# Twenty ranges of 32 edge tiles instead of sixteen of 34, and a message stage that works through two ranges and 24 gathered chunks at a time

**Trace summary.** The page is one execution under the profiler, slowest core; times in us unless marked ns, Lnnn a source line. Parts: engine busy times, 40 slices in busy tenths (PEclk is TensorE's granted clock), DMA queues, the critical chain, the costliest instruction groups (busy, mean ns, idle before and its releaser), DMA issues.

```text
span 3062.3 us, 53171 instructions
## 1 busy us (share of the span) xinstructions
PE 2555.6 (83%) x17714; PEld 2009.4 (66%) x17715; DVE 1732.9 (57%) x5040; ACT 932.6 (30%) x2523; POOL 1742.1 (57%) x1739
## 2 busy tenths in 40 slices
PE   1745677899999995999996689888889998988886
PEld 0114556777778884888885467666666676666665
DVE  7889998988877775000005544444444444444446
ACT  6404032555667774000001122222222222222220
POOL 2860522444555650755550577777777777777771
PEclk9995579999999998989997898999999899999998
DMA  8112111223233443645552322222222222222222
GB/s 315 34 33 94 30 47 47 100 105 136 102 144 145 154 172 106 217 181 218 217 212 74 89 74 74 77 77 77 77 77 78 77 66 70 77 77 77 78 77 59
DMA packets 120008, 324.35 MB, mean 106 GB/s; under 512 B 42594, under 2 KB 79303, under 8 KB 113335
## 3 DMA queue, kind: packets, MB, share of 16 engines
q0 software_dynamic: 57616, 96.07, 12.1%
q10 hardware_dynamic: 6624, 147.72, 12.0%
q1 hardware_dynamic: 55593, 78.37, 7.7%
HBM read 200.50 MB, written 121.53 MB: 105 GB/s over the span
## 4 chain that ended last, share of the span: by engine, by line
PE 34%; POOL 28%; DVE 20%; issue 12%; DMA 3%; ACT 2%; DVEq 1%; POOLq 0%; SPq 0%; ACTq 0%
POOL rows L594 27%; PE ps_feat L857 11%; PE ps_node L857 11%; DVE region_c L1621 8%; DVE region_c L1616 3%; PE ps_pre L845 3%; PE ps_extra L845 2%; POOL region_b L641 1%; PE ps_turn L845 1%; DMA rows<-table,idx 1%; DVE rows L1465 1%; ACT rows L1054 1%; PE ps_pre L958 1%; PE ps_sum L965 1%; DVE region_c L1269 1%
## 5 line engine op out<-in xcount | busy, mean ns | idle before, releaser
L594 POOL DMA_INDIRECT rows<-table,idx x1088 | 1048.6, 964 | 605.3 <-issue 325.5
L616 POOL DMA_INDIRECT permuted<-edge_rows_of,slot_of_edge x544 | 552.1, 1015 | 554.8 <-ACT region_a L1123 406.6
L1621 DVE TENSOR_SCALAR region_c<-iota_key,region_c 128x196 bf16<-128x196 f16 (+1 forms) x2432 | 516.0, 291 | 0.0
L857 PE MATMUL ps_node<-region_a,region_b 128*128 128x256 bf16 x3528 | 451.6, 273 | 1.8 <-ACT region_b L1085 1.8
L1603 DVE TENSOR_TENSOR rows<-rows,ps_pre 128x512 f32<-128x512 f32 x256 | 175.7, 686 | 483.8 <-DMA rows<-table,idx 299.9
L857 PE MATMUL ps_feat<-region_a,region_b 128*128 128x256 bf16 x3528 | 449.3, 274 | 0.0
L1175 ACT ACTIVATE rows<-rows 128x512 f32<-128x512 f32 x256 | 161.3, 630 | 794.9 <-DVE rows L1603 794.9
L857 PEld LDWEIGHTS ps_node<-region_a,region_b 128*128 128x128 bf16 x3528 | 343.8, 98 | 51.1 <-ACT region_b L1085 2.0
L857 PEld LDWEIGHTS ps_feat<-region_a,region_b 128*128 128x128 bf16 x3528 | 345.1, 99 | 47.6
L958 PE MATMUL ps_pre<-edge_w,region_a 128*128 128x512 f32 x512 | 300.5, 672 | 62.0 <-DMA region_a<-attr_t_in 62.0
L965 PE MATMUL ps_sum<-onehot,rows 128*128 128x64 f32 x2048 | 286.7, 286 | 26.8 <-ACT rows L1175 26.8
(11 more groups left out here) (246 smaller groups left out, 3246.8 us busy)
## 6 DMA issues: line engine op xcount, KB each, us to landing
counts<-region_a ACTq DMA_DIRECT2D x24, 3136.0 KB
region_a<-counts ACTq DMA_DIRECT2D x22, 3136.0 KB
rows<-table,idx POOLq DMA_INDIRECT x1088, 2.5
region_a<-attr_t_in SPq DMA_DIRECT2D x64, 256.0 KB
permuted<-region_b SPq DMA_DIRECT2D x17, 833.0 KB, 23.3
region_a<-permuted SPq DMA_DIRECT2D x17, 833.0 KB, 4.7
edge_rows_of<-edge_cols_in POOLq DMA_DIRECT2D x16, 578.0 KB, 4.5
permuted<-edge_rows_of,slot_of_edge POOLq DMA_INDIRECT x544
```

The lines of the kernel that those rows point to most:

```text
L594: nc.gpsimd.indirect_dma_start(rows[:, s, j * D:(j + 1) * D], None, tables[n], bass.IndirectOffsetOnAxis(ap=idx[:, h, k:k + 1], axis=0),). ...
L616: nc.gpsimd.indirect_dma_start(permuted, bass.IndirectOffsetOnAxis(ap=slot_of_edge[:, r * RT + k:r * RT + k + 1], axis=0), edge_rows_of[:, ...
L857: ins = mm(strip_bank(buf), parts[:, h, k], counts[buf][:, h], start=(h == 0 and k == 0), stop=(h == SB - 1 and k == PARTS - 1), skip_grou ...
L1621: ins = v.tensor_scalar(hot_key[:, u % 2, j, 0:n], iota_key[:, 0:n], visit_keys[:, at:at + 1], None, ALU.is_equal)
```

**Starting point.**

| | before |
|---|---|
| median of three runs | 3064.25 us |
| lowest, highest | 3063.87, 3080.15 us |
| profiled execution | 3064.12 us |
| its span | 3062.3 us |
| mean granted TensorE clock | 0.916 |
| busy share of the span: TensorE matmul, weight load | 83%, 66% |
| VectorE, ScalarE, GpSimd | 57%, 30%, 57% |
| chain that ended last: TensorE, GpSimd, VectorE, issue | 34%, 28%, 20%, 12% |

**Computes.**

```python
edge_index = jnp.stack([src, dst])
h = jnp.maximum(_layernorm(x, axis=-1), 0.0)
x = x + _L0_gnn_ref(h, edge_index, L0_gnn_W1, L0_gnn_b1, L0_gnn_W2, L0_gnn_b2)   # two graph convolutions
h = jnp.maximum(_layernorm(x, axis=-1), 0.0)
x = x + _L1_gnn_ref(h, edge_index, edge_attr_32, L1_gnn_W1, L1_gnn_b1, L1_gnn_W2, L1_gnn_b2)
...
def _L1_gnn_ref(x, edge_ids, edge_attr, W1, b1, W2, b2):
    row, col = (edge_ids[0], edge_ids[1])
    msg = jnp.concatenate((x[row], edge_attr), axis=1)
    msg = jax.nn.relu(msg @ W1 + b1)
    sums = jax.ops.segment_sum(msg, col, num_segments=n)
    cnt = jax.ops.segment_sum(jnp.ones((msg.shape[0],), msg.dtype), col, num_segments=n)
    agg = sums / jnp.maximum(cnt, 1.0)[:, None]
    out = jnp.concatenate((x, agg), axis=1)
    return jax.nn.relu(out @ W2 + b2)
```

**Patch.** There are 20 ranges of 32 tiles, 640 tiles in all, so that 928 tiles instead of 1024 are gathered in the message stage. A step of the message loop covers two ranges (28 units) and 24 chunks in 30 places; the last step has 16 chunks. Source indices of all gathered tiles are loaded once ahead of the stage, GpSimd's gathers stand in a row without a loop, and two further waits hold them back; attributes are loaded as soon as their place is free; a third PSUM bank takes block products, while the sums of the chunks keep one bank instead of two. ScalarE, not VectorE, copies the attributes of a unit. Of the scatters 13 ranges stand beside the building of the counts and 7 beside their second use (10 and 6 before). The sizes of the visits in the count stage are the same before and after.

```diff
-RANGES = 16
-RT = 34
+RANGES = 20
+RT = 32
-TILE_GROUPS = [(0, 10), (10, 20), (20, 30), (30, RT)]
+TILE_GROUPS = [(0, 8), (8, 16), (16, 24), (24, RT)]
-PACED = (10, 6)
+PAIRS = RANGES // 2
+PAIR_UNITS = 2 * DU
+PAIR_TURNS = 3
+PAIR_CHUNKS = PAIR_TURNS * SLOTS
+LAST_CHUNKS = (TURNS - FIRST_TURN) * SLOTS - (PAIRS - 1) * PAIR_CHUNKS
+MESSAGE_CHUNKS = (PAIRS - 1) * PAIR_CHUNKS + LAST_CHUNKS
+PAIR_STEPS = PAIR_UNITS + 2
+PREPARED_AT = (5, DU + 8)
+PACED = (13, 7)
...
+                def load_pair(k, turns, last):
+                    for i in range(turns):
+                        for h in range(2):
+                            sp.wait_ge(rows_added, k * PAIR_CHUNKS + (i * SLOTS + HALF * h + HALF + 2))
+                            load_attributes(k * PAIR_TURNS + (i + 1), h)
+                            if (i, h) == (1, 0) and not last:
+                                sp.wait_ge(B["source"], k * PAIR_UNITS + (DU + 1))
+                                load_blocks(k + 1, 0)
+                    if not last:
+                        sp.wait_ge(B["source"], k * PAIR_UNITS + (PAIR_UNITS + 1))
+                        load_blocks(k + 1, 1)
...
+            def gather_messages():
+                e = msg_pass
+                pool.wait_ge(message_rows_loaded, 16)
+                for c in range(MESSAGE_CHUNKS):
+                    s = c % SLOTS
+                    for j in range(TC):
+                        if j == 0:
+                            pool.wait_ge(e["added"], c + 1)
+                            pool.sem_inc(held["pool"])
+                        if j == 1 and c >= 6:
+                            pool.wait_ge(rows_added, c - 3)
+                            pool.sem_inc(held["pool"])
+                        if j == 2 and c >= 6:
+                            pool.wait_ge(pre_ready, c - 4)
+                            pool.sem_inc(held["pool"])
+                        nc.gpsimd.indirect_dma_start(
+                            rows[:, s, j * D:(j + 1) * D], None, tables[2],
+                            bass.IndirectOffsetOnAxis(ap=message_rows[:, c * TC + j:c * TC + j + 1], axis=0),
+                        ).then_inc(e["gathered"][s], 16)
...
-                gather(msg_pass, 2, 0, 2 * RANGES)
+                gather_messages()
...
-                banks = [ps_node, ps_feat]
+                banks = [ps_node, ps_feat, ps_sum[1]]
...
-                        products_of(k, c)
-                        if c < DU:
-                            spread(k, c)
-                        if c:
-                            sums_of(k, c - 1)
-                        if 1 <= c <= DU:
-                            block_products(k, c - 1)
-                        if 2 <= c:
-                            block_sums(k, c - 2)
-                    sums_of(k, 2 * SLOTS - 1)
+                def pair_of(k, chunks, last):
+                    for u in range(PAIR_STEPS):
+                        c = chunk_of(u, chunks)
+                        if c is not None and (not last or c + 2 < chunks):
+                            products_of(k, c + 2)
+                        if u < PAIR_UNITS:
+                            spread(k, u)
+                        if c is not None:
+                            sums_of(k, c)
+                        if 1 <= u <= PAIR_UNITS:
+                            block_products(k, u - 1)
+                        if 2 <= u:
+                            block_sums(k, u - 2)
...
+                def stage_attr(k, u):
+                    b0, n = unit_tiles(u % DU)
+                    if u % DU == 0:
+                        act.wait_ge(B[f"landed_{u // DU}"], k * 16 + 16)
+                    nc.scalar.activation(unit_attr[u % 2][:, 0:n * DE].rearrange("p (b c) -> p b c", c=DE),
+                                         landed[u // DU][:, b0:b0 + n, 0:DE].bitcast(F32), ACT.Copy).then_inc(B["staged"], 1)
...
+                def pair_of(k, chunks, last):
+                    for u in range(PAIR_STEPS):
+                        c = chunk_of(u, chunks)
+                        if c is not None and (not last or c + 1 < chunks):
+                            message(k, c + 1)
+                        if u + 1 < PAIR_UNITS:
+                            stage_attr(k, u + 1)
+                        elif u + 1 == PAIR_UNITS and not last:
+                            stage_attr(k + 1, 0)
+                        if u < PAIR_UNITS:
+                            take_attr(k, u)
+                        if 1 <= u <= PAIR_UNITS:
+                            block_message(k, u - 1)
...
-                    v.tensor_copy(block_attr.rearrange("p (b c) -> p b c", c=DE), landed[:, :, 0:DE].bitcast(F32))
...
+                def pair_of(k, chunks, last):
+                    added = 0
+                    for u in range(PAIR_STEPS):
+                        c = chunk_of(u, chunks)
+                        if u == DU + 2:
+                            add_range(k, 0, added)
+                        if u < PAIR_UNITS:
+                            source(k, u)
+                        if c is not None and (not last or c + 1 < chunks):
+                            hot(k, c + 1)
+                        if 1 <= u <= PAIR_UNITS:
+                            target(k, u - 1)
+                        if c is not None:
+                            if c % SLOTS == 0:
+                                _, bases = nc.values_load_multi_w_load_instructions(
+                                    chunk_window[0:1, 0, bass.ds(k * PAIR_CHUNKS + (FIRST_TURN * SLOTS + c), SLOTS)],
+                                    engines=[mybir.EngineType.DVE], min_val=0, max_val=NP - P)
+                            add(k, c, bases[c % SLOTS])
+                            added = c + 1
+                            if not last or c + 2 < chunks:
+                                products_in(k, c + 2)
+                        if u == PREPARED_AT[0]:
+                            prepare(k, 1)
+                        if u == PREPARED_AT[1] and not last:
+                            dve.wait_ge(B["target"], k * PAIR_UNITS + DU)
+                            prepare(k + 1, 0)
+                    add_range(k, 1, added)
...
```

More of the change, by code:

```diff
@@ L90 @@
 assert SEG % BANKS == 0
-assert DT % (SLOTS * TC) == 0 and TURNS - FIRST_TURN == 2 * RANGES and sum(UNIT_TILES) == SB and RT % 2 == 0
+assert DT % (SLOTS * TC) == 0 and LAST_CHUNKS == 2 * SLOTS and RANGES % 2 == 0 and DU % 2 == 0 and sum(UNIT_TILES) == SB and RT % 2 == 0
 assert DT * P >= RANGE_ROWS
-assert all((b - a) * SB <= 512 for a, b in TILE_GROUPS) and RT * P < OWN_EDGE and RANGES % RANK_BATCH == 0 and DU == 2 * SLOTS - 2
+assert all((b - a) * SB <= 512 for a, b in TILE_GROUPS) and RT * P < OWN_EDGE and RANGES % RANK_BATCH == 0
 assert sum(PACED) == RANGES and P % UNIT == 0
@@ L176, in build @@
         attr = carve(SLOTS * P).rearrange("p (s d) -> p s d", s=SLOTS)
-        block_attr = carve(SB * DE)
-        landed = carve(SB * ROW_WORDS, I32).rearrange("p (b c) -> p b c", c=ROW_WORDS)
+        landed = [carve(SB * ROW_WORDS, I32).rearrange("p (b c) -> p b c", c=ROW_WORDS) for _ in range(2)]
         block_lo_i = carve(SB, I32)
-        block_dst = carve(SB)
-        block_lo = carve((SB + 1) // 2, BF16)
+        block_dst = [carve(SB) for _ in range(2)]
+        block_lo = [carve((SB + 1) // 2, BF16) for _ in range(2)]
+        unit_attr = [carve(max(UNIT_TILES) * DE) for _ in range(2)]
+        message_rows = carve(NT - DT, I32)
         parts = region_b[:].bitcast(BF16).rearrange("p (h k d) -> p h k d", h=NB, k=PARTS)
@@ L298, in build @@
         x_loaded = sem("x_loaded")
+        message_rows_loaded = sem("message_rows_loaded")
         rows_reduced = sem("rows_reduced")
@@ L368, in build @@
         msgs_ready = sem("msgs_ready")
-        B = {k: sem(f"block_{k}") for k in ("landed", "prepared", "turned", "spread", "attr", "source", "pre",
+        B = {k: sem(f"block_{k}") for k in ("landed_0", "landed_1", "staged", "prepared", "turned", "spread", "attr", "source", "pre",
                                             "msgs", "target", "summed", "added")}
@@ L397, in unit_tiles, with chunk_of @@
             return first, UNIT_TILES[u]
+        def chunk_of(u, chunks):
+            c = u * chunks // PAIR_STEPS
+            return c if (u + 1) * chunks // PAIR_STEPS > c else None
         SEARCHES = [range(q * SB // 4, (q + 1) * SB // 4) for q in range(4)]
@@ L473, in store_table, with load_blocks @@
                                  ).then_inc(tab_stored[g % 2], 16)
-            def load_blocks(k):
-                sp.dma_start(landed, permuted[bass.ds(k * RANGE_ROWS, RANGE_ROWS), :].rearrange("(p b) c -> p b c", p=P)
-                             ).then_inc(B["landed"], 16)
+            def load_blocks(k, j):
+                sp.dma_start(landed[j], permuted[bass.ds(k * (2 * RANGE_ROWS) + j * RANGE_ROWS, RANGE_ROWS), :].rearrange("(p b) c -> p b c", p=P)
+                             ).then_inc(B[f"landed_{j}"], 16)
```

(177 more changed lines are left out.)

3 lines of the change are left out of this document (1 added, 2 removed).

**Outcome.** The edit saved 2.4% of the run time.

The kernel takes 2994.7 us (median of 8 runs, 2989.6 to 2996.1) against 3065.3 us before, measured beside it: a ratio of 0.976, 95% interval 0.975 to 0.978, 70.6 us less. The profiled execution has a span of 2997.2 us, 65.1 us less than before.

What follows compares the result with a forecast made beforehand. The prediction took GpSimd's gathers to bound the message stage before and TensorE, by a little, after. It summed 3064 us - 89 us for the stage + 15 us for the setup = 2990 us, range 2945 to 3055 us.

Steps and rivals of the forecast that it cites:

- The gathers: Message stage, GpSimd: 928 gathers instead of 1024 at 1.264 us each, 1173 us instead of 1294 us, 121 us less.
- TensorE was to take over by a little: Message stage: TensorE's work for 232 chunks and 280 units, 1209 us at clock 0.95, exceeds the gathers' 1173 us.
- 85 to 90 us forecast: Message stage: expected to take 1205 to 1210 us after the change, saving 85 to 90 us.
- The clock was to rise from 0.91 to 0.95: Message stage: TensorE's granted clock rises with early attributes, cutting its work from 1262 to 1209 us.
- The row that the 0.95 was taken from: Profile of the kernel before, from 1100 us on: TensorE called nearly always busy, its clock 0.95.
- The setup, 15 us: Early ranking on VectorE: four more range scans at 3.63 us, 14.5 us, taken as 15 us more.
- The rival: Message stage: clock stays 0.91, TensorE idle a tenth, stage 1418 us, kernel 3203 us; chance of slower by over 0.5%: 0.12.
- the 89 us written down: Message stage: the saving entered in the forecast sum, 3064 - 89 + 15 = 2990 us.

**Why the prediction came out right, and which steps did not.**

The time came out as forecast, 2994.7 us for 2990 us, and the main cause is the one forecast: 96 gathers fewer, at 1.27 us each, on GpSimd, the engine that set the pace of the message stage. The new steps with sixteen ranges and all 1024 gathers left in took 3069.2 us against 3067.4 us before, a ratio of 1.0007, so the new order of the steps by itself makes nothing shorter. That the sum came within 5 us is partly luck: it let the wrong engine end the stage, and parts that were off by 4 to 30 us made up for one another.

- The gathers: 121 us less was forecast, and the trace has 108 us less from the clear of the sums by target, with which the stage begins, to the last gather. The step was right; its size was off because one gather took 1.280 us after the change and not 1.264 us, 0.016 x 928 = 15 us in all. GpSimd was not held up for it: its instruction itself has a mean of 975 ns for 959 ns. The longer ones stand beside one operation of VectorE, the one-hot matrices of a unit's targets (L1854), of which there are more now: from 1970 to 2450 us the 126 gathers that overlap it take 1.03 us in the mean, the other 250 take 0.94 us. Whether the one makes the other longer was not tested.
- TensorE was to take over by a little, and its 1209 us of work to end the stage: this step failed. With a quarter of the gathers left out of the changed kernel it took 2957.7 us in one run, 37 us less, so gathers still set the pace of the nine full steps, though TensorE alone would be only 4% faster; its busy time came to 1179 us, not 1209 us. And the saving has another make-up: from the clear to the final update the stage shrank by 83 us, from 1315 to 1232 us, close to the 85 to 90 us forecast, but as 108 us less of gathers and 25 us more at the end, for which the sum had no term. There the last step has 16 chunks for the same 28 units, and the last gather ends 38 us ahead of the final update (13 us before). In these 38 us TensorE sets the pace, busy for 36 of the 40 us from 2914 to 2954 us, as forecast for the whole stage.
- The clock was to rise from 0.91 to 0.95, because TensorE would be nearly always busy and have its attributes early: the direction was right, and it rose further, to 0.99 in the full steps. The row that the 0.95 was taken from did not show the reason: TensorE is busy there for 361 of 400 us, 90%, hardly more than the 88% of the message stage. Early attributes alone did not do it: with them and 1024 gathers the clock was 0.89, because TensorE then stopped just as long for gathered rows. With the stops for attributes and most of those for rows gone it was 0.99. Made late again in the changed kernel, the attributes cost 62 us (3056.5 us), in the profiled executions about half as idle time of TensorE and half by its clock, which fell to 0.50 for 3 to 7 us behind 11 of 27 waits. The Trainium skill, "TensorE: Matmul & The Clock Gate", section "HAM oscillation — how this bites in real kernels", describes a clock that falls again at each recurring wait for a DMA, in an example with waits of about 3 to 5 us. This trace agrees in part: the waits here were shorter, 2.1 us in the mean, and fewer than half of them brought a fall.
- The setup, 15 us: it was 19 to 20 us. Only scans were counted, four at 3.63 us; all scans together took 10.4 us more, since each was shorter, and the reductions behind them and the operations ahead of them 9.8 us more. These 20.2 us of VectorE's time are as much as the delay, so none of them was hidden; with sixteen ranges in the new code the delay is gone (287.84 us against 307.44 us for the same instruction).
- The rival, 3203 us with TensorE at 0.91 and idle for a tenth: it did not come, but the run with late attributes shows that its kind was the right thing to fear; a wait of 2.1 us each turn brings back 62 of the 71 us.

In the sum the stage gave 83 us for the 89 us written down and the setup took 19 us for 15 us: 10 us less gain by the profiled executions, 65 us for 74 us, and 71 us by the medians.

The old order of steps with twenty ranges was not tried: its loop joins 16 chunks to each range, and 232 chunks don't divide so. How much the new order alone protects the gain is shown only through the attributes; the third bank and the single bank for sums were not taken apart.

**What to carry to other kernels.**

When one engine sets the pace and its work can be handed to another, the gain is the work handed over only as long as the receiver stays below the new pace. Compute both sums, and expect the best split where they meet; here the receiver is within 4% of it, and no further split was run. While GpSimd still had 1024 gathers to make, the early attributes, with all else that is new in the steps, gained nothing; once TensorE was nearly full, waits of 2 us per turn cost 62 us. So take the waits off the receiver in the same change. Look at the ends: if the last step has less of the one work and as much of the other, it runs at the pace of the other, here for some 25 us more.

**What the runs showed of the hardware.**

In the message stage TensorE's granted clock stands at one of two levels, 0.50 (1.2 GHz) and 1.00 (2.4 GHz); a mean such as 0.91 tells how long it stood at either. Read in windows of 0.5 us it was low for 218 of 1312 us before, for 278 of 1315 us with the new steps and all 1024 gathers, for 54 of 1230 us after the change, for 82 of 1281 us with the attributes late again and for 21 of 1188 us with three gathers of four. Past the start of the stage each fall stood a few us behind a stop of TensorE, but not each stop brought one. The busy share alone does not tell the clock: at 88 to 90% it was 0.91 to 0.93 before and 0.89 with the new steps and 1024 gathers. Which stops bring a fall was not found out.

More work for TensorE cost less time than its rows at the lower clock had said: 232 chunks and 280 units, 1262 us of busy time by the rows of before at a clock of 0.91, were 1164 us of busy time at 0.99 when GpSimd fetched only three of four tiles, within the 1187 us between 1725 and 2912 us.

GpSimd's pace for a gather of 128 rows hardly differed between a loop with loaded indices (1.264 us) and 1024 or 928 instructions in a row (1.269 and 1.280 us).
